# Up projection of a Kronecker expert layer: the first product with a block-diagonal operand of 128x128, half as many products, and the stage's buffers moved

### What does this kernel compute?

```python
def kmoe(x_flat, W_router, A, B, scale, bias, d_in1, d_in2, d_out1, d_out2, top_k):
    logits = x_flat @ W_router.T
    vals, idx = jax.lax.top_k(logits, top_k)
    probs = jax.nn.softmax(vals, axis=-1)
    xs = x_flat.reshape(-1, d_in1, d_in2)
    Ag = A[idx]
    Bg = B[idx]
    Y = jnp.einsum('nkoi,nij,nkpj->nkop', Ag, xs, Bg)
    out = jnp.einsum('nkop,nk->nop', Y, probs).reshape(-1, d_out1 * d_out2)
    return out * scale + bias
...
x_flat = x.reshape(-1, D1 * D2)                  # 512 tokens of 32 x 32
h = kmoe(x_flat, W_up, A_up, B_up, scale_up, bias_up, 32, 32, 64, 64, 2)
h = jax.nn.gelu(h, approximate=False)
y = kmoe(h, W_down, A_down, B_down, scale_down, bias_down, 64, 64, 32, 32, 2)
```

### What was edited?

The stationary operand of the first product becomes a block-diagonal square of 128x128 instead of two of 64x64 that stand in different halves of the array. One matmul with 128 rows and 128 columns now gives what two gave, from the same 64 moving columns, so a tile has 8 products where it had 16. The buffer x_bd takes twice the room (all 4096 columns of region_r); GpSimd zeroes its second half as well, in the first attention stage. The inputs of the second product (t_in) and of gelu (hb_in) move to other regions, and so does the raw table b_down, whose loads then wait for five more tiles of the second product.

```diff
--- before.py
+++ after.py
@@ -167,12 +167,12 @@
         up_hm = [region_t[:, 0:1024].bitcast(BF16), region_t[:, 1024:2048].bitcast(BF16)]
         up_lo = [region_t[:, 2048:3072].bitcast(BF16), region_t[:, 3072:4096].bitcast(BF16)]
         xT = region_x
-        x_pair = lambda b: region_r[:, (b % 2) * 1024:(b % 2) * 1024 + 1024]
-        x_bd = lambda t: region_r[:, (t % 4) * 512:(t % 4) * 512 + 512]
-        t_in = lambda t: region_r[:, 2048 + (t % 2) * 512:2560 + (t % 2) * 512]
-        hb_in = lambda t: region_r[:, 3072 + (t % 2) * 512:3584 + (t % 2) * 512]
+        x_pair = lambda b: region_r[:, (b % 2) * 2048:(b % 2) * 2048 + 2048]
+        x_bd = lambda t: region_r[:, (t % 4) * 1024:(t % 4) * 1024 + 1024]
+        t_in = lambda t: shared[:, (t % 2) * 512:(t % 2) * 512 + 512]
+        hb_in = lambda t: region_t[:, 2048 + (t % 2) * 512:2560 + (t % 2) * 512]
         u_bd = region_t[:, 0:2048]
-        raw_dn = region_t
+        raw_dn = [region_t[:, 0:2048], region_a[:, 4096:6144]]
         dn_hm, dn_lo = region_r[:, 0:2048].bitcast(BF16), region_r[:, 2048:4096].bitcast(BF16)
 
         wd_s = region_a[:, 0:4096]
@@ -289,7 +289,8 @@
         def x_block(b, g, x):
 
             q = (g // 2) * 2 + x
-            return (x_pair(b).rearrange("p (n x s i) -> p n x s i", x=2, s=2, i=32)[32 * g:32 * g + 32, :, x, g % 2, :],
+            return (x_pair(b).rearrange("p (n x P s i) -> p n x P s i", x=2, P=2, s=2, i=32)[
+                        32 * g:32 * g + 32, :, x, g // 2, g % 2, :],
                     xT[32 * q:32 * q + 32, b * 256:(b + 1) * 256].rearrange("p (n i) -> p n i", i=32))
 
         def inverse_std(eng, link, n, ks, home, done, used, lift):
@@ -374,9 +375,9 @@
             sp.wait_ge(g_pe, 32)
             for n in range(16):
                 if n >= 1:
-                    sp.wait_ge(s2_pe, n)
+                    sp.wait_ge(s2_pe, n if n < 8 else n + 5)
                 tb, half, at = n // 8, n % 2, (n // 2 % 4) * 512
-                sp.dma_start(raw_dn[64 * half:64 * half + 64, tb * 2048 + at:tb * 2048 + at + 512],
+                sp.dma_start(raw_dn[tb][64 * half:64 * half + 64, at:at + 512],
                              (a_down, b_down)[tb][:, at:at + 512]).then_inc(down_raw_in, 16)
 
             for n in range(16):
@@ -479,6 +480,9 @@
             pool.wait_ge(tables_up, 1)
             for j in ATT_STEPS[0]:
                 attention_step(0, j)
+                if j == 1:
+                    pool.memset(region_r[:, 2048:4096], 0.0).then_inc(tables_up, 1)
+                    pool.wait_ge(tables_up, 2)
 
             pool.wait_ge(m_xt, CHUNKS)
             pool.tensor_tensor(fold[:, :], ident[:, 0:64], ident[:, 64:128], ALU.add).then_inc(fold_ready, 1)
@@ -618,7 +622,7 @@
                  banks[:, 5, 256:512].rearrange("p (t q n) -> p t q n", q=4, n=4)).then_inc(ru["log"], 1)
 
             act.wait_ge(m_xt, CHUNKS)
-            act.wait_ge(tables_up, 1)
+            act.wait_ge(tables_up, 2)
             x_blocks_out(0)
             act.wait_ge(ru["gap"], 1)
             act.activation(egap[:, :], gap[:, :], ACT.Exp).then_inc(ru["egap"], 1)
@@ -647,7 +651,7 @@
             act.wait_ge(down_raw_in, 16 * 16)
             act.wait_ge(xbd_pool, 2 * TILES)
             act.wait_ge(h_ready, TILES)
-            raw = lambda tb: raw_dn[:, tb * 2048:(tb + 1) * 2048]
+            raw = lambda tb: raw_dn[tb]
             hm = lambda tb: dn_hm[:, tb * 2048:(tb + 1) * 2048]
             lo = lambda tb: dn_lo[:, tb * 2048:(tb + 1) * 2048]
             for tb in range(2):
@@ -979,11 +983,11 @@
 
             for tb in range(2):
                 dve.wait_ge(split_act, SPLIT + tb + 1)
-                raw = raw_dn[:, tb * 2048:(tb + 1) * 2048]
+                raw = raw_dn[tb]
                 dve.tensor_tensor(raw, raw, dn_hm[:, tb * 2048:(tb + 1) * 2048], ALU.subtract).then_inc(split_dve, 1)
             for tb in range(2):
                 dve.wait_ge(split_act, SPLIT + 2 * tb + 3)
-                raw = raw_dn[0:64, tb * 2048:(tb + 1) * 2048]
+                raw = raw_dn[tb][0:64, :]
                 dve.tensor_tensor(raw, raw, dn_lo[0:64, tb * 2048:(tb + 1) * 2048], ALU.subtract).then_inc(split_dve, 1)
 
             route(rd, lg_dn, 7, oh_dn, 1)
@@ -1344,11 +1348,8 @@
                         pe.wait_ge(tbd_ready, t - 2)
                     gb = by_token(g_b[:, t * 512:(t + 1) * 512])
                     for m in range(8):
-                        for P in range(2):
-                            rows = slice(64 * P, 64 * P + 64)
-                            ins = pe.matmul(banks[rows, t % 3, m * 64:(m + 1) * 64],
-                                            x_bd(t)[rows, m * 64:(m + 1) * 64],
-                                            gb[rows, m // 2, m % 2, :], start=True, stop=True)
+                        ins = pe.matmul(banks[:, t % 3, m * 64:(m + 1) * 64], x_bd(t)[:, m * 128:(m + 1) * 128],
+                                        gb[:, m // 2, m % 2, :], start=True, stop=True)
                     ins.then_inc(s1_pe, 1)
                 t = j - 1
                 if t >= 0:
```

### What did one profiled run look like?

The page is one execution under the profiler, slowest core; times in us unless marked ns, Lnnn a source line. Parts: engine busy times, 40 slices in busy tenths (PEclk is TensorE's granted clock), DMA queues, the critical chain, the costliest instruction groups (busy, mean ns, idle before and its releaser), DMA issues.

```text
span 468.1 us, 18953 instructions
## 1 busy us (share of the span) xinstructions
PE 384.5 (82%) x8234; PEld 305.4 (65%) x8234; DVE 298.9 (64%) x912; ACT 266.2 (57%) x498; POOL 159.5 (34%) x241
## 2 busy tenths in 40 slices
PE   1998778669998777798777788878997499999996
PEld 0865555559997777655666677766765356777754
DVE  2588456435777767763554454753897888888853
ACT  2498654455668777496334242436877475766541
POOL 6138642540014444131001110413357055544444
PEclk9999888598999999999899898988999789999999
DMA  7941110100002233003000000001300000000001
GB/s 211 240 124 25 25 25 22 24 2 3 5 17 73 70 104 95 27 1 92 3 3 6 3 6 3 6 3 55 103 2 2 2 0 25 22 24 25 23 25 45
DMA packets 22611, 18.35 MB, mean 39 GB/s; under 512 B 2080, under 2 KB 18848, under 8 KB 22528
## 3 DMA queue, kind: packets, MB, share of 16 engines
q1 hardware_dynamic: 22528, 17.14, 13.4%
HBM read 13.47 MB, written 2.10 MB: 33 GB/s over the span
## 4 chain that ended last, share of the span: by engine, by line
PE 66%; DVE 14%; issue 9%; ACT 8%; DMA 2%; SPq 1%; DVEq 0%; ACTq 0%
PE banks L1349 6%; PE banks L1459 5%; PE banks L1515 5%; PE banks L1534 5%; PE banks L1367 4%; PE banks L1481 4%; PE banks L1429 4%; PE banks L1380 4%; PE banks L1170 3%; PE banks L1160 3%; PE banks L1264 3%; ACT region_a L547 3%; PE banks L1331 3%; PE banks L1332 3%; DVE region_a L1009 3%
## 5 line engine op out<-in xcount | busy, mean ns | idle before, releaser
L537 ACT ACTIVATE region_a<-banks 128x1024 f32<-128x1024 f32 (+2 forms) x49 | 38.2, 802 | 29.4 <-PE banks L1429 19.2
L511 POOL TENSOR_TENSOR region_a<-region_h 128x512 f32<-128x512 f32 x32 | 39.7, 1272 | 40.9 <-DVE region_h L1118 40.8
L537 ACT ACTIVATE region_h<-banks 128x512 f32<-128x512 f32 (+2 forms) x40 | 30.4, 776 | 33.5 <-PE banks L1160 16.6
L491 POOL COPY region_r<-region_x 32x256 f32<-32x256 f32 x64 | 25.2, 394 | 67.0 <-PE banks L1349 64.1
L520 POOL TENSOR_TENSOR x_res<-x_res,w_att 128x128 f32<-128x128 f32 x32 | 13.9, 456 | 91.7 <-DVE w_att L1030 91.7
L1022 DVE COPY region_t<-banks 64x1024 f32<-64x1024 f32 x16 | 19.6, 1228 | 39.6 <-PE banks L1481 38.3
L537 ACT ACTIVATE region_t<-banks 64x1024 f32<-64x1024 f32 x16 | 16.3, 1017 | 42.6 <-PE banks L1481 39.6
L1367 PE MATMUL banks<-region_r,region_a 64*64 64x64 f32 x1024 | 29.0, 225 | 11.9 <-issue 11.9
L1429 PE MATMUL banks<-shared,region_r 128*64 128x128 bf16 x1024 | 33.7, 220 | 6.0 <-issue 3.2
L1349 PE MATMUL banks<-region_h,region_r 64*64 64x64 f32 x1024 | 37.2, 217 | 0.5 <-issue 0.5
L1349 PEld LDWEIGHTS banks<-region_h,region_r 64*64 64x64 f32 x1024 | 34.3, 133 | 2.2 <-issue 2.2
(11 more groups left out here) (211 smaller groups left out, 948.1 us busy)
## 6 DMA issues: line engine op xcount, KB each, us to landing
x_res<-in_x SPq DMA_DIRECT2D x8, 256.0 KB, 8.3
region_h<-in_ctx SPq DMA_DIRECT2D x8, 256.0 KB, 3.9
region_a<-in_w_down_router SPq DMA_DIRECT2D x16, 128.0 KB, 3.1
region_t<-in_ctx SPq DMA_DIRECT2D x8, 256.0 KB, 3.4
out_x<-x_res SPq DMA_DIRECT2D x8, 256.0 KB, 2.3
region_t<-region_h SPq DMA_DIRECT2D x12, 128.0 KB, 2.4
region_t<-in_a_down SPq DMA_DIRECT2D x8, 128.0 KB, 3.0
region_t<-in_b_down SPq DMA_DIRECT2D x8, 128.0 KB, 2.9
```

The costliest lines, as they stand in the source:

```text
L491: pool.tensor_copy(dst, src).then_inc(xbd_pool, 1)
L511: pool.tensor_tensor(h_s(k)[:, part], h1_s[:, part], h2_s[:, part], ALU.add).then_inc(ff["h"], 1)
L537: return act.activation(dst, src, ACT.Copy)
```

### What were the times without the change?

| what | value |
| --- | --- |
| time, median of 3 runs | 465.53 us (462.8 to 466.4) |
| profiled execution: its own time, its span | 469.93 us, 468.1 us |
| TensorE matmul busy | 384.5 us, 82% of the span, 8234 records |
| TensorE weight load busy | 305.4 us, 65% |
| VectorE busy | 298.9 us, 64% |
| ScalarE busy | 266.2 us, 57% |
| chain of waits that ended last | TensorE 66%, VectorE 14%, issue 9%, ScalarE 8% |
| mean granted TensorE clock | 0.94 |
| queue that carries instructions (q8) | 65 packets, 1.06 MB |

### Did it help?

The kernel now needs 4.9% more time.

The kernel after takes 488.95 us (median, 487.18 to 489.42) against 465.96 us: a ratio of 1.049, 95% interval 1.045 to 1.054, or 23.0 us slower. Its profiled execution took 487.18 us, with a span of 485.4 us at a mean granted clock of 0.943.

What follows compares the result with a forecast made beforehand. TensorE's time per tile was taken to bound the up-projection stage: 32 tiles of 2.3 to 2.4 us make 74 to 77 us, 12 to 15 us more than before, with the gaps closed. Forecast 478 us, range 470 to 486.

Steps and rivals of the forecast that it cites:

- The bound: Up-projection stage, 61.5 us: the chain runs on TensorE alone, so what TensorE spends on a tile sets the stage.
- The pace of the wide product: First product of the up-projection: the 128-column load sets 110 to 118 ns a record, 1.76 to 1.88 us a tile.
- The gaps: Up-projection: TensorE waits for instructions, about 1 us every second tile; these 12 us should close almost wholly.
- the sum of a tile: Up-projection: first and second product together take 2.3 to 2.4 us a tile after the change.
- 26 to 30 us of additional work: First product of the up-projection: 1.76 to 1.88 us a tile against 0.93, more TensorE work over 32 tiles.
- its sum over whole tiles: Up-projection: 32 tiles of 2.3 to 2.4 us are 74 to 77 us, 12 to 15 us more than before.
- Its 74 to 77 us for the stage: Up-projection stage after the change, as 32 tiles of 2.3 to 2.4 us, where it was 61.5 us.
- Its 478 us: Whole kernel: forecast time after the change, range 470 to 486 us; slower by over 1% at 0.82.

### Why was the prediction wrong in size and right in direction?

**Main cause.** The kernel became 23.0 us slower mainly because one load of a 128x128 f32 operand takes 112 ns of TensorE, while the two 64x64 products that it replaces had run side by side in different parts of the array at 29 ns a record, 58 ns together. Half as many products are not half the work when the halves were already concurrent. With the old products on the new buffers the kernel took 468.05 us, against 467.69 us for the kernel before in the same runs; with each block loaded as two halves of 64 columns, all 128 rows kept, 469.96 us. The products alone made the loss, and in them the one wide load. The second cause is that the wide product and the small one now take turns, and each change of shape costs TensorE time.

**The bound was read rightly.** The prediction took TensorE's time per tile for what sets the stage. After the change TensorE was busy for 82.2 of the stage's 82.4 us, and 32 tiles of 2.57 us are that stage.

**The pace of the wide product was read rightly.** It was taken from a product of the same shapes elsewhere in the trace before, 118 ns a record, and expected at 110 to 118 ns; 112 ns was measured, 115 ns with the slow first distance of each product. That the load sets it, not the moving columns, shows in three lengths at full clock: 112 ns with 32 moving columns (a kernel that leaves out half of the first product's), with 64 (the kernel after) and with 128 (line 1516, another stage). The Trainium skill, "TensorE: Matmul & The Clock Gate", section "LDWEIGHTS (loading the stationary operand)", has the load's time go with its columns alone, whatever the rows; an estimate by its formula is about 107 ns for 128 columns. At the full clock the trace lies 5 ns above that estimate; at a granted clock of 0.50, in the kernel with 32 moving columns, the distance was 215 ns, twice the estimate.

**The gaps closed, as forecast.** Before, TensorE stood 12.4 us of the stage in "issue" (11.9 us ahead of the second product, 0.5 us ahead of the first); after, none of weight. The prediction took the gaps for TensorE waiting for its instructions. No run changed that alone, but the trace of the kernel before bears it out: from each of the stage's 15 gaps to the next TensorE has 256 instructions (126 matmul records, 126 or 127 loads, the rest semaphore instructions), and each gap ended 1.2 to 1.6 us after a packet of 16384 bytes had ended in the queue that carries instructions. The kernels with 128 matmul records a tile (the one before, the old products on the new buffers, the blocks in halves) all have stages of 61.5 to 63.4 us, though TensorE's time for a tile without gaps differs, 1.42 us in the first and 1.73 us (1.09 + 0.64) in the last. The Trainium skill, "Runtime: NRT & Kernel Launch", section "Instruction fetch mechanics", says that instructions come in blocks of 256; the places of the gaps agree.

**The step that failed is the sum of a tile.** The prediction added the records of the two products, 2.3 to 2.4 us, and put going from one to the other at nothing. In the trace a tile takes 2.57 us. At their steady distances, 112 ns in the wide product and 60 ns for four records of the small one, its 16 and 32 records make 2.27 us. The other 0.30 us lie at the two changes of shape: 202 ns from the wide product to the small one, 150 ns back, and a slow first distance in each product. That is 9.6 us over 32 tiles. With the changes made half as often a tile fell from 2.57 to 2.42 us, by half of the 0.30 us, and the kernel from 488.95 to 484.91 us. Before, both products used squares of 64x64, the records of one began among the last of the other, and no such cost was seen. With the blocks in halves of 128x64 it came back: a tile without gaps took 1.73 us where the pairs of 64x64 had taken 1.42 us, at the same steady pace of 58 to 59 ns for two records; there, shorter gaps made up for it (about 5 us of idle time, not 12.4). The Trainium skill, "TensorEngine Tiling (Array Packing)", section "Key Properties", says that going to another tiling mode drains TensorE; the 0.30 us a tile agree with that.

**The balance.** The wide loads cost 16 x 112 ns in place of 32 x 29 ns, 0.86 us a tile and about 27.5 us over 32 tiles; the changes of shape cost 9.6 us. The closed gaps give 16.1 us back: that is the stage before, 61.5 us, less 32 tiles of 1.42 us. Of these, 12.4 us had been idle time, and most of the rest was the slow start behind each gap, where five records took 0.34 us and not 0.08 us. Together this makes 21.0 us, and the stage became 20.9 us longer. The prediction priced the gaps at their idle 12 us alone, so its 26 to 30 us of additional work less 12 us make 14 to 18 us, while its sum over whole tiles, by which it went, makes 12 to 15 us. Its 74 to 77 us for the stage, with 9.6 us for the changes, would have been 84 to 87 us, a little above the measured 82.4 us; with the steady 2.27 us a tile the sum is 72.6 + 9.6 = 82.2 us. Its 478 us also lay near the low end of its own 12 to 15 us. The last 2 us of the 23.0 us can't be placed: the kernel before alone varied between 462.8 and 467.85 us, and in the two profiled executions the part behind the stage was 270.1 us long before and 265.4 us after.

### What carries over to other kernels?

Before merging small products into a block-diagonal one, look in the timeline at the distance of their records: if pairs already run side by side, the merger need not gain time and can lose it, as here in f32 with 64 moving columns, where the load of the wide operand sets the pace. If small and full shapes alternate in a loop, put a term for each change of shape into the sum (here 0.15 us), and group products of one shape. An average distance over a short product holds such a term already in part; take the steady distance and the changes apart. A gap in the chain that closes hides part of such a loss: without the 16.1 us given back, this change would have cost about 39 us.

### What did the hardware show that was not expected?

When the wide product was run with 32 moving columns instead of 64, the granted clock fell from 1.00 to 0.50 (the 1.2 GHz level of two) some 6 us into the stage, and stayed there to its end, though TensorE was busy for 100.00 of the 100 us from 150 to 250 us. Before it fell, TensorE had run the gather ahead of the stage at 1.00 almost without a break (27.48 of 27.50 us busy). So at half the moving columns the kernel took 549.03 us, 60 us more than with all of them. A busy TensorE is not by that alone one that keeps its clock; the granted clock of the stage has to be read beside its busy time. With 64 moving columns the clock stayed at 1.00 in the stage. The kernel with 32 was executed once, so that the narrower product took the clock away is likely but not shown.
